# Placing the units of a Mamba and mixture-of-experts kernel one by one: leads and lags on five in-order queues, and two square roots moved from GpSimd to ScalarE

**Profile.** One profiled execution on the slowest core, in us unless ns is written; L12 is line 12 of the kernel. 1 busy time (PEld: TensorE's weight loads), 2 busy tenths in 40 slices (PEclk: granted clock), 3 DMA queues, 4 the chain that ended last, 5 costly groups with the idle time before them and its releaser, 6 DMA issues.

```text
span 4617.3 us, 56113 instructions
## 1 busy us (share of the span) xinstructions
PE 3632.1 (79%) x16000; PEld 2285.9 (50%) x16000; DVE 3829.4 (83%) x3990; ACT 3280.2 (71%) x4895; POOL 4074.0 (88%) x2223
## 2 busy tenths in 40 slices
PE   3588888888888888888888888888888888876465
PEld 1354555555545555555555545554555454553344
DVE  2899989898989988889989999888989899882433
ACT  3687778787777877878777777787877778772111
POOL 3999999999999999999999999999999999991576
PEclk7798999899999989999989999999989999988666
DMA  3222222222222222222222222222222221220665
GB/s 121 87 75 74 79 80 99 95 99 99 94 100 75 72 66 94 96 98 100 99 95 99 75 72 72 88 99 95 99 99 94 100 75 71 74 77 17 173 158 131
DMA packets 147381, 423.30 MB, mean 92 GB/s; under 512 B 15520, under 2 KB 98656, under 8 KB 113776
## 3 DMA queue, kind: packets, MB, share of 16 engines
q1 hardware_dynamic: 123504, 362.73, 21.3%
q0 software_dynamic: 23552, 56.64, 6.5%
HBM read 333.17 MB, written 52.59 MB: 84 GB/s over the span
## 4 chain that ended last, share of the span: by engine, by line
POOL 39%; issue 22%; DVE 19%; PE 9%; ACT 8%; DMA 2%; POOLq 0%; DVEq 0%; ACTq 0%; SPq 0%
POOL hs L377 19%; POOL hs L386 13%; DVE ps L1165 9%; ACT ps L537 3%; DVE hs L1165 3%; PE ps L884 2%; DVE hs L1175 2%; PE ps L814 2%; DVE xc L1069 2%; POOL dtu L433 2%; PE ps L858 1%; POOL hs L473 1%; POOL rstd L399 1%; DVE xn L1090 1%; ACT L537 1%
## 5 line engine op out<-in xcount | busy, mean ns | idle before, releaser
L377 POOL TENSOR_TENSOR hs<-dtu,b_all 128x1024 f32<-128x1024 f32 x1024 | 2409.4, 2373 | 3.4
L537 ACT ACTIVATE ps<-dt,neg_a 128x512 f32<-128x512 f32 x2048 | 1327.2, 682 | 290.0 <-DVE hs L1175 146.5
L814 PEld LDWEIGHTS ps<-ident,hs 128*128 128x128 f32 x8192 | 1013.9, 151 | 584.9 <-issue 393.3
L1165 DVE TENSOR_TENSOR_SCAN ps<-ps,hs 128x1024 f32<-128x1024 f32 x544 | 1244.2, 2287 | 46.0 <-ACT ps L537 23.8
L814 PE MATMUL ps<-ident,hs 128*128 128x128 f32 x8192 | 1151.4, 290 | 117.3 <-POOL hs L386 75.8
L1165 DVE TENSOR_TENSOR_SCAN hs<-ps,hs 128x1024 f32<-128x1024 f32 x480 | 1088.1, 2278 | 170.2 <-ACT ps L537 147.4
L386 POOL TENSOR_TENSOR hs<-hs,c_all 128x1024 f32<-128x1024 f32 x480 | 1137.0, 2369 | 59.5 <-DVE hs L1165 46.1
L1175 DVE TENSOR_TENSOR hs<-ps,c_all 128x1024 f32<-128x1024 f32 x544 | 665.7, 1224 | 34.4
L924 PE MATMUL ps<-mT,w_sgu 128*128 128x512 f32 x1024 | 522.4, 635 | 12.5 <-DVE hid L1122 9.0
L858 PE MATMUL ps<-xd,w_dt 32*128 32x512 f32 x256 | 185.3, 810 | 234.0 <-ACT dt L609 223.1
L537 ACT ACT_TABLE_LOAD x219 | 281.0, 1283 | 117.3 <-POOL dt L435 113.9
(11 more groups left out here) (127 smaller groups left out, 4448.9 us busy)
## 6 DMA issues: line engine op xcount, KB each, us to landing
b_all<-bc SPq DMA_DIRECT2D x128, 1024.0 KB, 6.0
c_all<-bc SPq DMA_DIRECT2D x128, 1024.0 KB, 7.9
dt<-dtu POOLq DMA_DIRECT2D x64, 512.0 KB, 4.6
table<-rows SPq DMA_DIRECT2D x32, 640.0 KB, 3.8
xin<-x SPq DMA_DIRECT2D x32, 512.0 KB, 3.5
out<-mT SPq DMA_DIRECT2D x32, 512.0 KB, 3.7
c_all<-egu_w SPq DMA_DIRECT2D x64, 256.0 KB, 2.8
c_all<-edown_w SPq DMA_DIRECT2D x64, 128.0 KB, 3.0
```

Of the source, the lines that this page charges most:

```text
L377: pool.tensor_tensor(ring(h, hf, n), dtu[:, JH * hf:JH * hf + JH, :], b_all[:, n, :].unsqueeze(1).broadcast_to([P, JH, L]), ALU.mult)\
L537: i = act.activation(state_of(n)[:, k, :], dt[:, j, :], ACT.Exp, scale=neg_a[:, j, n:n + 1])
L814: m = pe.matmul(ybank[:, i, k * P:(k + 1) * P], ring(h, hf, n)[:, k, i * P:(i + 1) * P], ident[:, :], start=False, stop=(n == N - 1), is_t ...
L1165: dve.tensor_tensor_scan(inputs if s in ON_POOL else whole, whole, inputs, 0.0, ALU.mult, ALU.add).then_inc(state_ready, 1)
```

**Starting point.**

- median of 3 runs: 4615.25 us
- the profiled execution (its span): 4617.3 us
- busy: POOL, DVE, PE, ACT: 88%, 83%, 79%, 71%
- first input product of sequence 0 starts: 92.6 us
- first input product of sequence 31 may start: 4058.5 us
- last gating of y (sequence 31) starts: 4184.1 us
- end: 4617.3 us

**Change tried.** Every unit of work gets a place of its own on every engine, counted in steps from the start of its sequence's scan (negative: prep, 32 and more: post). A helper `due(b, h, at, s)` says which sequence's unit is due at step s. Turns -2, -1, 32 and 33 run through the same code, so that lead-in and tail need none of their own.

```diff
-            turn(0, 0, True, False)
+            for b in (-2, -1, 0, 1):
+                turn(b, b % 2)
...
+        def due(b, h, at, s):
+            away = at // NS
+            if at % NS != s or isinstance(b, int) and not 0 <= b - away < B:
+                return None
+            return b - away, (h - away) % 2
...
-                    to = ahead(b, h, s, LEAD, prep)
-                    if to:
-                        scan_input(*to)
-                    if s in ON_POOL:
-                        read_state(b, h, s)
+                    for k in range(NS):
+                        to = due(b, h, INPUT_AT[k], s)
+                        if to:
+                            scan_input(*to, k // N, k % N)
+                    for k in ON_POOL:
+                        to = due(b, h, READ_AT[k], s)
+                        if to:
+                            read_state(*to, k)
...
-LEAD = 3
-LAG = 2
-SIZES = (28, 8)
-INPUTS = (29, 9)
+INPUT_AT = (-2, -2, -2, 2, 4, 4, 5, 6, 8, 9, 13, 13, 13, 13, 13, 14, 15, 16, 17, 20, 21, 21, 21,
+            22, 23, 25, 25, 26, 26, 26, 27, 29)
+SIZES, INPUTS, SKIP_AT = (-4, 8), (-2, 12), (-2, 12)
```

The square roots leave POOL. ACT forms them as exp(-0.5 * ln(var + eps)), and POOL keeps a negation and a product (`shift_x`; `scales_x1` and `shift_x1` are alike):

```diff
-                pool.tensor_tensor(rstd[:, 0:2, :], rstd[:, 0:2, :],
-                                   minus_half[:, :].rearrange("p (a i) -> p a i", a=2), ALU.pow)\
...
+            def scales_x(p):
+                act.wait_ge(moments0, 2 * p + 2)
+                act.activation(rstd[:, 0, :].unsqueeze(2), mv[:, 0, :, 1:2], ACT.Ln, bias=eps[:, 0:1])
+                act.activation(rstd[:, 1, :].unsqueeze(2), mv[:, 0, :, 1:2], ACT.Ln, bias=eps[:, 1:2],
+                               scale=1.0 + EPS).then_inc(scales0_ready, 1)
+                act.wait_ge(scales0_ready, 3 * p + 1)
+                act.activation(rstd[:, 0:2, :], rstd[:, 0:2, :], ACT.Exp, scale=-0.5).then_inc(scales0_ready, 1)
```

After each Gelu, Sigmoid and Silu, ACT at once loads a table that holds both Exp and Ln:

```diff
+            def exponents():
+                act.preload_act_table_set("natural_log_exp_and_others")
...
                 act.activation(mT[:, :, :], mT[:, :, :], ACT.Gelu).then_inc(gelu_done, 1)
+                exponents()
```

More of the change, by code:

```diff
@@ L263, in store_bc, with spread_b @@
                 sp.dma_start(bc[h], xd[32:64, :]).then_inc(bc_stored, 16)
-            def spread(p, h, c):
+            def spread_b(p, h, c):
                 if c == 0:
@@ L1059, in moments_x, with conv @@
                 dve.wait_ge(x_loaded, 16 * p + 16)
-                wait(dve, scales0_ready, 6 * p)
-                moments(ln0, 0, p, xin)
-            def conv(p, j):
+                wait(dve, scales0_ready, 3 * p)
+                wait(dve, shift0_ready, 2 * p)
+                moments(moments0, 0, p, xin)
+            def conv(p, h, j):
                 dve.wait_ge(conv_begun, p * J + j + 1)
@@ L1185, in _, with scan_state @@
-            moments_x(0)
-            for s in range(NS):
-                prep_at(0, s)
-            moments_x(1)
+            def scan_state(b, h, s):
+                hf, n = s // N, s % N
+                g = b * NS + s
+                dve.wait_ge(decay_ready, g + 1)
+                dve.wait_ge(input_ready, g + 1)
+                whole = state_of(n).rearrange("p j l -> p (j l)")
+                inputs = ring(h, hf, n).rearrange("p j l -> p (j l)")
+                dve.tensor_tensor_scan(inputs if s in ON_POOL else whole, whole, inputs, 0.0,
+                                       ALU.mult, ALU.add).then_inc(state_ready, 1)
@@ new lines, in read_state, with turn @@
+            def read_state(b, h, s):
+                hf, n = s // N, s % N
+                if hf == 0:
+                    dve.wait_ge(c_in[n // BCN], 16 * b + 16)
+                dve.wait_ge(state_ready, b * NS + s + 1)
+                dve.tensor_tensor(ring(h, hf, n), state_of(n),
+                                  c_all[:, n, :].unsqueeze(1).broadcast_to([P, JH, L]), ALU.mult)\
+                    .then_inc(readout_ready, 1)
+            def turn(b, h):
+                for s in range(NS):
+                    core = due(b, h, s, s)
+                    if core:
+                        scan_state(*core, s)
+                    for hf in range(2):
+                        to = due(b, h, GATE_AT[hf], s)
+                        if to:
+                            gate_y(*to, hf)
+                    if core and s not in ON_POOL:
+                        read_state(*core, s)
+                    for f in range(FM):
+                        to = due(b, h, V_DVE[f], s)
+                        if to:
+                            glu(to[0], f)
+                    for c in range(2):
+                        to = due(b, h, MT_DVE[c], s)
+                        if to:
+                            add_m(*to, c)
+                    to = due(b, h, MOMENTS2, s)
+                    if to:
+                        moments_x1(to[0])
+                    to = due(b, h, R_DVE, s)
+                    if to:
+                        read_logits(to[0])
+                    for k in range(KS):
+                        to = due(b, h, SU_DVE[k], s)
+                        if to:
+                            mul_up(to[0], k)
+                    to = due(b, h, CHOOSE, s)
+                    if to:
+                        choose(to[0])
+                    for c in range(2):
+                        to = due(b, h, DN_DVE[c], s)
+                        if to:
+                            add_shared(to[0], c)
+                    for j in range(J):
+                        to = due(b, h, X_DVE[j], s)
+                        if to:
+                            conv(*to, j)
+                    to = due(b, h, MOMENTS0, s)
+                    if to:
+                        moments_x(to[0])
```

709 lines of the change are left out of this document (340 added, 369 removed).

**Effect.** Change in run time: -3.8%.

The changed kernel takes 4439.49 us, the median of 4 runs (4437.1 to 4444.55), against 4615.34 us for the kernel before beside it: a ratio of 0.9619 (95% interval 0.9606 to 0.9633), 176 us less. The forecast was 4343 us, 272 less. The sign was right, and 65% of the forecast gain came. The time lies 0.5 us inside the upper end of the range (4440 us), which the forecast had taken from its SP case.

What follows compares the result with a forecast made beforehand. POOL and DVE, both near their limit, bound the kernel, DVE after the change; 90.5 + 31 x 119.5 + 118 + 432 = 4345 us profiled, 2 us less for the median: 4343 us, range 4295 to 4440.

Steps and rivals of the forecast that it cites:

- SP case: B's and C's chunks land together late, POOL stands: 122.5 us a turn, 4441 us; counted within a rival of chance 0.15.
- DVE's wait for PE's sums: At the turn's start, sums of steps 28 to 31 end before y is gated: 2.2 us a turn go.
- the Sigmoid: At scan 13, decays come behind ACT's Sigmoid: 0.6 us of DVE's wait remains, against 1.49 before.
- C's second chunk: Lands at 13 to 15 us, POOL's readout asks at 15.5: cover 1 to 2 us, costed at nothing.
- The landing: Step sizes' DMA before the memset lands after 5.0 us; POOL waits 0.4 to 1 us, with 1.6 to spare.
- the passage: Turn's end, chain memset, load, decays, scan: 4.4 us shorter, of which DVE can gain 4.0 us a turn.
- My layout: One turn's new order by hand: PE reaches each ring buffer 3 us or more early; 118.9 us a turn.
- unforeseen waits: Allowance for waits a hand layout doesn't find (semaphores, PE's matmuls drawn out): 0.6 us a turn.
- scan 5: Decays come last there, ACT being held by y's transposes: DVE waits 0.3 us.
- POOL's arithmetic: Both norms' scales leave POOL, about 1.0 of 5.0 us stays: 4.0 us less of POOL a turn.
- only the arithmetic comes: Rival: POOL gains its 4.0 us, waits form anew elsewhere: 123.9 us a turn, 4487 us; chance 0.15.

Runs made afterwards that it cites:

- x1: a3 with 14 turns written out in the loop's body, so it jumps back once instead of 14 times: 4340.98 us, ratio 0.94.
- a1: The changed kernel with C's first chunk waiting for the landing of the step sizes' DMA and B's second chunk behind it: 4383.56 us, ratio 0.9489.
- the second edit: The changed kernel with POOL's readout of state 15 at step 16 instead of 18 and the second norm's shift a step earlier; alone 4439.7 us.
- k1: The changed kernel's code (scales on ACT, its table loads) with all places, leads and lags as before the change: 4621.56 us, ratio 1.0011.
- b1: The kernel before, with only the exponentials' table loaded straight behind each SiLU, GELU and Sigmoid: 4622.22 us, ratio 1.001.
- p1: The changed kernel with both norms' square roots back on POOL, places and table loads as changed: 4577.23 us, ratio 0.9908.
- k3: k1 with dt's block (projection, Exp, Ln) one to two steps later, where the change has it: 4692.21 us, ratio 1.0148.
- k2: k1 with the change's varying leads of products, POOL readouts and state sums, no other place changed: 5244.37 us, ratio 1.1359.
- a3: The changed kernel with the edit of a1 and the second edit together: 4361.48 us, ratio 0.9443.

**Why the prediction was right, and where its size was off.**

**The frame held, and the range by luck.** The turn's work came out within 0.3 us on POOL and ACT; DVE's wait for PE's sums is gone; at the Sigmoid the forecast 0.6 us remain (0.6 in each of ten turns, in the change and in x1). C's second chunk, whose cover I called thin, is waited for by nobody in ten turns: the SP case did not come, although the time is nearly its 4441. That number was also added up wrongly. By the prediction's own terms its 122.5 us a turn give 90.5 + 31 x 122.5 + 118 + 432 = 4438 us, and 4436 for the median. So the measured 4439.49 lies in the range only by a bound from a case that did not happen, and by a slip of 5 us in it.

**The landing (the term that was furthest off).** I carried 5.0 us from the middle of the turn to the passage and put POOL's wait at 0.4 to 1 us, inside its 1.6 to spare. But that row was read where SP issued nothing large. The new table puts 3 MB and x just ahead of the passage's DMA; it lands after 7.5 us, POOL waits 2.05 us, and since DVE's first scan needs POOL's first product, DVE waits 2.45. I had followed the spreads for what they carry (the SP rival), not for what they delay. a1 gives 56 us back: 5 in the lead-in, where the first landing stood behind spreads as well, and 48 in the turns.

**PE in the logits' way.** My layout followed whether PE reaches each ring buffer early enough for POOL, and not the other direction: PE waiting at sum 15 for POOL's late readout, with the logits behind it, at the lower clock in six turns of ten. The 0.6 us of unforeseen waits was meant for such things; this one alone is 1.23 us a turn. Taken away alone it gave nothing that could be measured, behind a1 22 us.

**The loop's jump.** The prediction has no term for it. It stands in the kernel before as well, as PE's 3 us of "issue" at every second turn, but DVE's first scan hardly waited for it there. In the change it is in part hidden behind the late product, too, and costs DVE about 1 us at the third scan of a turn with a jump. Only when the landing is put right does it stand open at the first scan, under POOL's name though POOL was done. With both other edits in, it is worth 20 us.

In this order 56 + 22 + 20 = 98 us, against the 96 that were missing, and the turn of x1 is 119.44 us where 119.5 was forecast. In another order the shares would be others: the second edit alone gave nothing. And the match of the turn is in part luck. The forecast had 115.9 us of DVE's work and 3.6 of standing; ten turns of x1, the one jump among them, have 114.8 and 5.0. The wait for decays at scan 5 was put at 0.3 us and is 1.1 to 1.4 in six turns of ten.

**The parts.** The prediction added -4.0 us for POOL's arithmetic, -4.0 for the passage, -2.2 for the sums, as if each brought its own. The runs deny it. In the old places the arithmetic and table loads bring nothing (k1), nor do the loads alone (b1). The new places without the arithmetic bring 40 us (p1), with it 176. So the rival "only the arithmetic comes" (4487) was too kind: alone, in the loop of two turns, it is worth 0. What holds k1 at 128 us a turn is open in part. Its traces show 3.1 us of DVE standing at each jump of the loop, and 126.9 us in the turns without one; of the 3.8 us a turn that I expected only 0.9 show in those, and the one wait that I suspected is not it (k3).

**What to carry to other kernels.**

When queues of several engines are each 90% full and meet at few buffers, a saving may show only together with the places laid out for it: here the set gave 176 us, and its parts 0 and 40. Price the set, and test a single move in both directions before believing it. When a DMA's landing decides a passage, read its time at that place and list what else is issued in the 10 us before. And look for time that repeats with the loop's period, not the turn's. It may belong to the jump, whatever the wait names; compare turns with and without a jump before calling a saving worthless.

**What the runs showed of the hardware.**

- At a jump back of the loop engines stand for microseconds in which the profile shows nothing to wait for: PE 3.0 us on average in the kernel before, DVE 3.6 us in x1, ACT 2.6 us in the change, and POOL 5.5 us at the one jump of x1, while in the loop of two turns no such wait of POOL's products is over 0.2 us. ACT's and POOL's rows:

```profile
2053.86 1.30 ACT L540 ACTIVATE ps<-dt,neg_a 128x512 f32<-128x512 f32 x2 [2.62 <-issue]
```

```profile
POOL hs L392 <- issue: 5.5, 1, 5.5
```

- POOL's three operations that start within 5.3 us of its own DMA issue take 2.59 to 2.62 us, those ahead of it 2.34 to 2.36 (a1's passage above). So the dt product of L435 in a1 takes 2.6 us, where in the change, 7.5 us behind the issue, it takes 2.36. In the kernel before the two operations behind the issue at 2128.01 take 2.48 and 2.46 us. Why they are longer is not shown.
- The clock granted to PE fell to 0.50 behind waits of 2.18 and 0.68 us, and one projection took 1.7 us longer; a turn earlier, behind waits of 2.19 and 0.68 us, it was back at 1.00 for the same projection. Over ten turns it was 0.88 in k2, 0.91 in k1, 0.96 in the change and 0.98 in a3, where PE stood idle for 24%, 16%, 16% and 16% of the time.
- POOL's product took 2373 ns on average before and 2388 after, beside a DVE that is busy 94% of ten turns instead of 90%: over 32 products that is 0.5 us a turn, the most that the denser overlap of the two can have cost there.
